# A decoder layer on one core: a product issued ahead of the side jobs, a copy behind the exponentials, two queues at the start, loads moved into the last batch

### What does this kernel compute?

```python
# differential self-attention, 8 heads, two halves of 16
L1 = einsum('bhnd,bhmd->bhnm', l2norm(q1), l2norm(k1)) * cos_scale
L2 = einsum('bhnd,bhmd->bhnm', l2norm(q2), l2norm(k2)) * cos_scale
G  = tanh(delta_gain * (L1 - L2))
attn = softmax(L1 + G) - lambda_full * softmax(L2 - G)
y = einsum('bhnm,bhmd->bhnd', attn, v)
y = y * rsqrt(mean(y * y) + RMS_EPS) * subln_weight * 0.5
x = x + y @ Wo.T + bo
# cross-attention over ctx, 16 heads of 16, with a mask
x = x + softmax(where(mask == 0, -1e9, Q @ K.T / 4)) @ V @ w_o.T
# two-layer MLP whose weights are composed from 32 of 64 primitives
W1 = einsum('k,kir,kro->io', softmax(top32(fc1_logits)), A1[idx], B1[idx])
W2 = einsum('k,kir,kro->io', softmax(top32(fc2_logits)), A2[idx], B2[idx])
x = x + gelu(layernorm(x) @ W1) @ W2
```

### What does the change do?

Four things are moved; no arithmetic is added or taken away.

- In a tile of the self-attention TensorE issues the difference product of the next tile before the slot's jobs, where it stood behind them. ScalarE copies a head's products after the tanh and the exponential of that tile, where the copy stood before them.
- The scratch writes and reads of the first four heads are issued by two engines, queries by SyncE and keys by ScalarE; SyncE goes on with the other four.
- The first four pairs of primitives are loaded during the last batch of the cross-attention, three of them between its row transfers, and three are weighted there. Before, all were loaded after the last row transfer and weighted after the batch.
- Behind the last batch, the first products of all four pairs alternate with the five jobs that are left, and the second products follow.

```diff
+        def first_heads(engine, kind):
+            h = slice(0, 4)
+            scr, j0 = (scr_q, 0) if kind == "q" else (scr_k, 1)
+            engine.wait_ge(parts_ready, 3)
+            for j, i in ((0, 0), (1, 1)) if kind == "q" else ((0, 0), (1, 1), (2, 0)):
+                engine.dma_start(scr[h, :, j].rearrange("h two d s -> (h two) d s"),
+                                 part16[:, i, 2 * j0, :]).then_inc(scr_written[0], 16)
+            engine.wait_ge(scr_written[0], 80)
+            for half in range(2):
+                for i in range(2):
+                    p0 = 64 * half + 32 * i
+                    rows = scr[h, half] if kind == "q" else scr[h, half, i:i + 2]
+                    engine.dma_start(heads[p0:p0 + 32, j0, h], rows.rearrange("h j d s -> (j d) h s")
+                                     ).then_inc(heads_ready[0], 16)
...
             def spread_first_heads():
-                for c in range(KC):
-                    sp.wait_ge(parts_ready, 1 + 2 * c + 2)
-                    write_heads(c)
-                    sp.wait_ge(scr_written[c], 80)
-                    place_heads(0, c)
+                first_heads(sp, "q")
+                sp.wait_ge(parts_ready, 5)
+                write_heads(1)
+                sp.wait_ge(scr_written[1], 80)
+                place_heads(0, 1)
...
+            def load_pairs(i0, i1):
+                for i in range(i0, i1):
+                    for two in range(2):
+                        load_primitive(sp, i, i, two)
...
+                if not one:
+                    sp.wait_ge(picked, 2)
+                    sp.wait_ge(mnext_ready, B)
+                    for c in range(KC):
+                        sp.wait_ge(xparts_ready[c], 2 * B)
+                        sp.wait_ge(xscr_written[c], 144 * B)
+                    load_pairs(0, 2)
                 shift_rows(b, 2, jobs.of["mxT", 1])
+                if not one:
+                    load_pairs(2, 3)
...
                     shift_rows(b, 4, jobs.of["mxT", 3])
                 else:
-                    sp.wait_ge(picked, 2)
...
-                    for i in range(DEEP):
-                        for two in range(2):
-                            load_primitive(sp, i, i, two)
+                    load_pairs(3, DEEP)
...
# TensorE, self_sequence
-                    if t in jobs.slot:
-                        job = jobs.slot[t]
-                        self_job(job, jobs, *job_sequence(job, b, par))
-                    if others and t in others:
-                        cross_job(*CROSS_AHEAD[others[t]], others[t])
                     if not before and t + 1 == TILES // 2:
                         pe.wait_ge(heads_ready[1], 128)
                     if t + 1 < TILES:
...
                         difference(T + TILES, 1 - par, 0)
+                    if t in jobs.slot:
+                        job = jobs.slot[t]
+                        self_job(job, jobs, *job_sequence(job, b, par))
+                    if others and t in others:
+                        cross_job(*CROSS_AHEAD[others[t]], others[t])
...
             pe.wait_ge(xexp_done, 2 * UNITS * B)
-            pe.wait_ge(weighted, 2)
+            pe.wait_ge(weighted, 2 * DEEP)
+            cross_behind(0)
             compose_first(0, True, False)
-            cross_behind(0)
-            pe.wait_ge(weighted, 4)
-            compose_first(1, False, False)
-            for n in range(1, len(CROSS_BEHIND)):
-                cross_behind(n)
+            cross_behind(1)
+            compose_first(1, False, False, range(1))
+            cross_behind(2)
+            compose_first(1, False, False, range(1, KC))
+            cross_behind(3)
+            compose_first(2, False, False)
+            cross_behind(4)
+            compose_first(3, False, False)
...
-            for i in range(2):
+            for i in range(DEEP):
                 compose_second(i, i == 0, False).then_inc(composed, 1)
-            for i in range(2, DEEP):
-                compose(i, i)
...
# ScalarE, self_sequence
-                    if t % NB == 1 and t > 1:
-                        head_products(b, t // NB - 1)
-                    elif t == 1 and before:
-                        head_products(b - 1, H - 1)
...
                     exps(T, t)
+                    if t % NB == 1 and t > 1:
+                        head_products(b, t // NB - 1)
+                    elif t == 1 and before:
+                        head_products(b - 1, H - 1)
...
-            for job in second.each({"xT", "q", "k"}):
-                if job[0] == "xT":
-                    evacuate_job(job, 1)
-                else:
-                    square(job)
+            for job in second.each({"xT"}):
+                evacuate_job(job, 1)
+            first_heads(act, "k")
+            for job in second.each({"q", "k"}):
+                square(job)
...
# VectorE, cross_sequence; WEIGHED = {10: 0, 11: 1, 12: 2}
+                    if not one and t in WEIGHED:
+                        i = WEIGHED[t]
+                        dve.wait_ge(pair_loaded[i], 128)
+                        weigh(i, i)
...
-            for i in range(2):
-                dve.wait_ge(pair_loaded[i], 128)
-                weigh(i, i)
+            dve.wait_ge(pair_loaded[DEEP - 1], 128)
+            weigh(DEEP - 1, DEEP - 1)
...
-            for i in range(2, DEEP):
-                dve.wait_ge(pair_loaded[i], 128)
-                weigh(i, i)
```

More of the change, by code:

```diff
@@ L99 @@
 AHEAD_SLOTS = {0: 0, 2: 1, 6: 2, 8: 3, 12: 4, 15: 5, 17: 6, 18: 7, 20: 8, 28: 9}
+WEIGHED = {10: 0, 11: 1, 12: 2}
 CROSS_BEHIND = (("group", 3), ("yT", 0), ("yT", 1), ("o", 0), ("o", 1))
@@ L892, in _, with compose_first @@
             cross_sequence(B - 1, cross_last(), False)
-            def compose_first(i, first, final):
+            def compose_first(i, first, final, rows=range(KC)):
                 for n in range(2):
-                    for m in range(KC):
+                    for m in rows:
                         last = nc.tensor.matmul(bank[2 * m + n][:], pa1[i][:, m * P:(m + 1) * P],
@@ L1607, in finish_cross, with weigh @@
                     vec.tensor_tensor(xb, XJOB, xb, ALU.add).then_inc(xjob_read, 1)
+            def weigh(j, i):
+                vec.tensor_scalar(pa1[i], pa1[i], pw[:, 0, bass.ds(j, 1)], None, ALU.mult).then_inc(weighted, 1)
+                vec.tensor_scalar(pb2[i], pb2[i], pw[:, 1, bass.ds(j, 1)], None, ALU.mult).then_inc(weighted, 1)
             def cross_sequence(b, jobs, one, two):
@@ L1764, in _ @@
             cross_sequence(B - 1, cross_last(), False, False)
-            def weigh(j, i):
-                vec.tensor_scalar(pa1[i], pa1[i], pw[:, 0, bass.ds(j, 1)], None, ALU.mult).then_inc(weighted, 1)
-                vec.tensor_scalar(pb2[i], pb2[i], pw[:, 1, bass.ds(j, 1)], None, ALU.mult).then_inc(weighted, 1)
-            for i in range(2):
-                dve.wait_ge(pair_loaded[i], 128)
-                weigh(i, i)
+            dve.wait_ge(pair_loaded[DEEP - 1], 128)
+            weigh(DEEP - 1, DEEP - 1)
             for n, (kind, i) in enumerate(CROSS_BEHIND):
```

### What does the profiler show before the change?

One profiled execution on the slowest core, in us unless ns is written; L12 is line 12 of the kernel. 1 busy time (PEld: TensorE's weight loads), 2 busy tenths in 40 slices (PEclk: granted clock), 3 DMA queues, 4 the chain that ended last, 5 costly groups with the idle time before them and its releaser, 6 DMA issues.

```text
span 1667.8 us, 23533 instructions
## 1 busy us (share of the span) xinstructions
PE 1518.8 (91%) x6698; PEld 664.3 (40%) x6698; DVE 1032.3 (62%) x2007; ACT 883.1 (53%) x1157; POOL 481.0 (29%) x856
## 2 busy tenths in 40 slices
PE   3889999899999998869898999999998799999999
PEld 2323323233323332323242433334333366666666
DVE  5687887788888778677675776777675110121210
ACT  1477777677777877615555565565665300222221
POOL 5132433333342424254434362543611000000000
PEclk9899999999999999978999999999999999999999
DMA  4340303030303140333233333423330577000000
GB/s 160 88 108 22 92 31 83 31 83 30 82 30 83 34 107 23 87 99 109 66 110 90 102 93 105 114 78 107 85 84 8 128 202 176 0 25 13 25 13 26
DMA packets 99959, 126.45 MB, mean 76 GB/s; under 512 B 10262, under 2 KB 86486, under 8 KB 98582
## 3 DMA queue, kind: packets, MB, share of 16 engines
q1 hardware_dynamic: 96028, 117.50, 25.6%
q10 hardware_dynamic: 3840, 7.87, 1.9%
HBM read 90.41 MB, written 34.91 MB: 75 GB/s over the span
## 4 chain that ended last, share of the span: by engine, by line
PE 69%; DVE 15%; issue 8%; ACT 6%; DMA 1%; POOL 1%; SPq 1%; DVEq 0%; ACTq 0%; POOLq 0%
PE psum L628 9%; PE psum L771 7%; PE psum L958 7%; PE psum L949 7%; PE psum L745 6%; PE psum L757 4%; DVE SS L1455 4%; PE psum L735 4%; PE psum L896 3%; PE psum L722 3%; PE psum L903 3%; PE psum L599 3%; DVE mx L1585 3%; PE psum L641 3%; PE psum L618 3%
## 5 line engine op out<-in xcount | busy, mean ns | idle before, releaser
L1455 DVE SCALAR_TENSOR_TENSOR SS<-psum,cs,G 128x512 f32<-128x512 f32 x512 | 356.7, 743 | 133.6 <-ACT G L990 108.2
L1585 DVE TENSOR_REDUCE mx<-psum 128x1 f32<-128x512 f32 x480 | 313.1, 688 | 143.0 <-PE psum L745 139.3
L1080 ACT ACTIVATE PP<-psum 128x1024 f32<-128x1024 f32 x256 | 257.6, 1023 | 179.3 <-PE psum L757 168.5
L996 ACT ACTIVATE PP<-SS 128x1024 f32<-128x1024 f32 x256 | 269.2, 1052 | 61.7 <-DVE SS L1455 61.4
L628 PE MATMUL psum<-PP,v 128*64 128x512 f32 x1024 | 281.4, 628 | 13.3 <-ACT PP L996 13.3
L990 ACT ACTIVATE G<-psum,cs 128x512 f32<-128x512 f32 x256 | 175.4, 685 | 103.8 <-PE psum L618 100.9
L745 PE MATMUL psum<-heads 96*128 96x512 bf16 x480 | 173.6, 392 | 15.2 <-DVE mx L1585 11.5
L757 PE MATMUL psum<-heads 99*128 99x512 bf16 x508 | 156.5, 391 | 17.9 <-issue 17.7
L771 PE MATMUL psum<-PP,vx 128*32 128x512 f32 x1024 | 140.7, 622 | 4.7 <-ACT PP L1080 4.7
L1155 ACT ACTIVATE heads<-psum 128x512 f32<-128x512 f32 x64 | 38.2, 597 | 160.5 <-PE psum L949 160.5
L1526 DVE TENSOR_TENSOR xs<-psum,xs 128x512 f32 (+1 forms) x16 | 11.1, 692 | 180.0 <-PE psum L958 180.0
(11 more groups left out here) (208 smaller groups left out, 1973.8 us busy)
## 6 DMA issues: line engine op xcount, KB each, us to landing
scr_xk<-part SPq DMA_DIRECT2D x96, 128.0 KB
heads<-scr_xk SPq DMA_DIRECT2D x32, 384.0 KB, 4.2
heads<-scr_q SPq DMA_DIRECT2D x64, 128.0 KB, 4.2
heads<-scr_k SPq DMA_DIRECT2D x64, 128.0 KB, 4.5
v<-in_mask SPq DMA_DIRECT2D x8, 1024.0 KB, 5.0
sq<-scr_n SPq DMA_DIRECT2D x28, 256.0 KB
scr_k<-part SPq DMA_DIRECT2D x48, 128.0 KB
scr_xq<-part SPq DMA_DIRECT2D x48, 128.0 KB
```

Of the source, the lines that this page charges most:

```text
L996: nc.scalar.activation(PP[:, kb // 2, 2 * (kb % 2):2 * (kb % 2) + 2], SS[:, kb % 2], ACT.Exp).then_inc(exp_done, 1)
L1080: nc.scalar.activation(PP[:, kb % 2, 2 * p:2 * p + 2], psum[:, 2 * p:2 * p + 2], ACT.Exp, scale=float(XD) ** -0.5).then_inc(xexp_done, 1)
L1455: vec.scalar_tensor_tensor(SS[:, kb % 2, half], PAIR[kb % 2][half][:], cs[:, half, h:h + 1], G[:, kb % 2], ALU.mult, (ALU.add, ALU.subtrac ...
L1585: vec.tensor_reduce(mx[:, i % NB, 4 * g + i // NB:4 * g + i // NB + 1], MAXB[i % 2], AX.X, ALU.max, negate=True).then_inc(m_done, 1)
```

### How long did it take before?

| | before |
|---|---|
| median of 3 runs | 1667.46 us (1667.34 to 1674.51) |
| the profiled execution | 1669.61 us, span 1667.8 us |
| TensorE matmul busy | 1518.8 us, 91% of the span |
| VectorE busy | 1032.3 us, 62% |
| ScalarE busy | 883.1 us, 53% |
| GpSimd busy | 481.0 us, 29% |
| share of the chain that ended last | TensorE 69%, VectorE 15%, issue 8%, ScalarE 6%, DMA 1% |

### Did it help?

Change in run time: +2.2%.

The changed kernel takes 1706.96 us (median of 4 runs, 1702.30 to 1709.11) against 1667.6 us for the kernel before (median of 4 runs): 1.0222 times as long, with a 95% interval of 1.0187 to 1.0257. It is slower by some 39 us. The profiled execution took 1705.21 us, with a span of 1703.4 us.

What follows compares the result with a forecast made beforehand. The prediction took TensorE to set the pace in the self-attention, though not everywhere, with its idle time as the most a better order could give. It summed 1667.5 - 11 - 3 - 4 = 1649.5, so 1650 us, between 1632 and 1666.

Steps and rivals of the forecast that it cites:

- copying a head's products behind the exponential takes 0.58 us out of the way of a tanh: Self-attention, ScalarE: moving the head copy behind the exponential frees 0.58 us for a tanh that stood directly behind the copy.
- way to the other side: Self-attention: late head copy keeps TensorE waiting about 0.8 us at 64 heads; with a late row transfer, 1690 us; chance 0.10.
- A third of TensorE's idle time, 11 us, for the self-attention: Self-attention: next difference product ahead of jobs and head copy behind the exponential recover a third of TensorE's idle time, 11 us.
- the limit that the prediction took it for: Self-attention: TensorE's idle 5.2%, about 33 us over a stage of about 626 us, is all a better order can give.
- Two queues at the start, 3 us: Start: sharing placing transfers and writes between two queues saves about 3 us before the first product; the 3.12 us landing stays.
- Primitives loaded in the last batch, 4 us: After the cross-attention: earlier loading and small jobs spread between products, less a row-transfer charge, save a net 4 us.
- 5.5 and 2 us of gain less 3 us: After the cross-attention: up to 5.5 us from earlier loading, about 2 us from hidden copies, less 3 us for a row transfer.
- the 2.54 us of idle time behind the last batch: After the cross-attention: TensorE waits 2.54 us for the first weighted primitive, part of what loading earlier removes.
- The slow first group: After the cross-attention: TensorE's first group takes 6.39 us against 3.44 us a little later; loading earlier was to help.
- the small jobs: After the cross-attention: the remaining small jobs, spread between products, hide about 2 us of copies.
- The charge of 3 us for the row transfer behind the loads: Last cross-attention batch: loads now stand in front of a row transfer on the same queue, costing 3 us.

### Why was the prediction wrong?

**The main cause.** The changed kernel took 1706.96 us against 1667.6 us because ScalarE, in the self-attention, copies a head's accumulator only behind an exponential, and TensorE may not start the next head's products with the values until that copy is out. TensorE's idle time ahead of these products rose from 13.3 to 52.4 us, 51.6 of it ended by the copy. With the copy alone put back ahead of the tanh the kernel took 1656.32 us instead of 1706.96; with the copy moved only one place up, ahead of the exponential, it took 1649.97 us.

**The step that failed** is "copying a head's products behind the exponential takes 0.58 us out of the way of a tanh": it counted what the copy held up, and put at nothing what waits for the copy. The exponential takes 1.05 us and waits for VectorE's logits of its own tile besides (0.70 us on the mean of the 64 that stand in front of a copy), so the copy waited for both. At one head boundary the old head's accumulator was complete at 459.56 us, the copy began at 461.89, and TensorE, VectorE and the next scores all stood behind it.

The prediction had this very mechanism as its way to the other side, at about 0.8 us for each of 64 heads, with an end at 1690 us and a chance of 0.10. The mechanism was right. Its size agrees as a sum, 51.6 us over 64 heads is 0.81 us, but in part by luck: TensorE waited at 34 heads, 1.5 us each. Its end does not follow from its own numbers, since 64 times 0.8 us on top of 1650 us is 1701 us before any late row transfer. And it had no term for the slower work behind the waits: with the copy alone moved behind the exponential, TensorE's busy time in the self-attention rose from 583.5 to 599.9 us and the granted clock fell from 0.98 to 0.96. The chance was too low: two rows known beforehand, the copy on the chain that ended last and TensorE short of idle time, already said that a wait here falls on the bottleneck.

On ScalarE and TensorE the traces show each engine starting its instructions in the order of the program, a ready one behind one that waits. The Trainium skill says so on its page "PSUM — Partial Sum Buffer", section "Engine vs sequencer instructions": ScalarE's queue is strictly first in, first out, and matmuls start and complete in program order. The trace agrees: the copy was held 2.33 us (461.89 - 459.56) after its data were there, behind a tanh and the exponential.

**A third of TensorE's idle time, 11 us, for the self-attention.** The size came out, by luck, and not in this way. With the copy in its old place, putting the difference product ahead of the side jobs gave 10.2 us (1666.52 to 1656.32 us). ScalarE did wait less ahead of the tanh, 54.1 instead of 99.5 us for the difference product, but TensorE waited longer for the tanh, 34.6 against 16.8 us. TensorE's idle time in the stage did not fall by the new order, it rose from 42.9 to 48.5 us; its busy time fell from 596.1 to 583.5 us, because the first weights of a job are now loaded while the difference product runs. Nor was the idle time the limit that the prediction took it for. It estimated 33 us from two stretches, over a stage of 626 us that ends at 688 us; the last tanh starts at 702.9 us, and from 62 to 703 us TensorE was idle for 45.2 us. With the copy between tanh and exponential, which gave another 6 us, it is idle for 44.9 us, and the stage is 15.4 us shorter from first to last tanh than before. The copy's place decided the sign.

**Two queues at the start, 3 us.** The queries and keys of the first four heads are split, written to scratch and read back into place by eight transfers. From the end of the last split part that they need to the first difference product it took 14.4 us before (48.11 to 62.46) and 14.0 us after (49.18 to 63.17): 0.4 us. The eight placing transfers were issued in 3.74 us instead of 5.48 us, but one issue on the path still took 2.36 us, and the wait from the end of the issues to the product grew from 2.9 to 4.3 us. The part that was sized as gain was given back in the landing. In the four variants that were run, the changed kernel with the place of the copy, TensorE's order or both moved, the start is the new one, and the same way took 12.85 to 13.85 us, so the gain was between 0.4 and 1.5 us in five traces.

**Primitives loaded in the last batch, 4 us.** The net came out by luck: the way from the last exponential of the cross-attention to the end became 3.8 us shorter, but the terms were wrong (as stated, 5.5 and 2 us of gain less 3 us, they make 4.5 us). The prediction read the 2.54 us of idle time behind the last batch as TensorE waiting for the first weighted primitive. In the trace of before, VectorE's two weightings of that primitive started at 1305.23 and 1305.50 us at 0.35 us each; they were over 3 us before TensorE fell idle at 1309.07. The wait is put down to "issue", which means that the profile shows nothing that released it, and it stayed: 2.69 us after, with the first three primitives long weighted and the fourth weighted at 1344.29. The slow first group only went from 6.39 to 5.79 us, and early loading had no hold on it, since its slowness goes with the clock: behind that idle time the granted clock was 0.57 over the group before and 0.60 after, against 1.00 over the later group of 3.44 us. The gain came in the main from the small jobs: before, two copies of 0.61 us and two additions of 0.70 us stood alone between TensorE's groups, with 3.0 us of idle time on TensorE; spread between the products they no longer show. The charge of 3 us for the row transfer behind the loads was also too high: TensorE waited 1.05 us for it once, and the cross-attention as a whole took 561.3 us against 561.1.

**What stays open.** What the idle 2.5 to 2.7 us behind the last batch waits for was not tested. And the way from the last tanh to the first exponential of the cross-attention was longer by 1.8 to 4.3 us in the changed kernel and all four variants, also in the one whose self-attention is that of before (46.1 against 42.9 us). There three groups of TensorE products on the chain took 2.9 us longer in that kernel, out of 3.2 us, at a lower granted clock, as the last section shows; why the clock was lower was not tested. Nor was it tested why the granted clock of the self-attention is lower with the late copy; that it goes with the copy's place is shown by the kernels that differ in nothing else (0.96 and 0.98).

### What carries over to other kernels?

Before an instruction is moved later on an engine, ask two questions of the trace: what does it hold up where it stands, and who waits for its result; the second is the one that sets its latest place. Here a copy that frees an accumulator did best behind work that is ready, and ahead of work that waits for another engine: one place on ScalarE, ahead of or behind one exponential, was worth 57 us here (1649.97 against 1706.96). TensorE's idle time is not all that a better order can give: the order that gained 10.2 us left TensorE idle for 5.7 us longer, and made its jobs shorter. An idle time that the profile puts down to "issue" names no producer, so an earlier producer is no reason to expect it to go.

### What was not expected of the hardware?

A second issuing engine hardly shortened the first placement. In the changed kernel all eight issues took 3.74 us on two queues against 5.48 us on one; most took 0.35 to 0.47 us, but the third on each queue took over 2 us (2.36 and 2.33 us, and 2.24 us on one queue before). With the copy put back, and with copy and order put back, no issue was long and all eight took 1.8 us; the first product then came 6.2 and 5.9 us after the end of the issues, against 4.3 us in the changed kernel and 2.9 us before. What was saved in issuing was lost in landing. What makes an issue long was not tested.

The same work at the same place ran at two speeds. Between the self-attention and the cross-attention the projections of four matmuls took 1.82 us before and 3.43 us in the kernel with copy and order put back, though both have the same order there. The busy times by stretch, of the kernel before and then of that kernel (the figure before the DMA share is the granted clock):

```profile
735.00:742.00 7.00, 4.30 (x19) 2.10 (x20) 4.89 (x11) 1.79 (x3) 0.41 (x1) 1.00 0.00 0
```

```profile
735.00:742.00 7.00, 6.22 (x16) 2.79 (x14) 3.38 (x6) 1.19 (x2) 0.00 (x0) 0.56 0.00 0
```

The granted clock was 1.00 in one and 0.56 in the other, close to the lower of its two levels, 1.2 of 2.4 GHz, after a stretch in which TensorE was much of the time idle in both (busy for 5.18 of 12 us from 712 us on before, and for 4.92 of 12 us from 710 us on in the other). The Trainium skill, page "TensorE: Matmul & The Clock Gate", section "What's actually happening", has these two levels, the lower at half the rate; the two durations agree with it (3.43 against 1.82 us).
